# Feed-forward attention normalised after the product with the values, and the experts' matrices loaded one by one

## The diff under test

The probabilities are left unnormalised (after Exp). A second group of sixteen small matmuls, with a matrix of ones and zeros in place of the values, writes the sums of each head beside the outputs in PSUM bank 7, already spread over the head's 8 rows. VectorE takes the reciprocal of these sums (128 x 112) and multiplies the outputs by it. ScalarE's evacuation with the values' bias goes; the bias, multiplied by w_o, is added once to the output bias row. VectorE's sum over the probabilities and its reciprocal (120 x 16) go, and so does GpSimd's product. The first and the second matrix of an expert have semaphores of their own; from expert 2 on, the first is loaded once the other expert's first matrix has been split, and no longer only after the outputs of the expert that had the slot.

```diff
@@ sync, experts
-            def expert(e, u):
-                sp.dma_start(w1r[:, u, :], w1_v[e]).then_inc(m_w[u], 16)
-                sp.dma_start(w2r[:, u], w2_v[e]).then_inc(m_w[u], 16)
+            def first_matrix(e):
+                sp.dma_start(w1r[:, e % 2, :], w1_v[e]).then_inc(m_w[e % 2], 16)
+            def second_matrix(e):
+                sp.dma_start(w2r[:, e % 2], w2_v[e]).then_inc(m_wo[e % 2], 16)
...
             for e in range(2, NE):
-                sp.wait_ge(m_w[e % 2], 32 * (e // 2))
                 sp.wait_ge(m_wl, e - 1)
+                first_matrix(e)
                 sp.wait_ge(m_out, CH * (e - 1))
-                expert(e, e % 2)
+                second_matrix(e)
@@ gpsimd
+            pool.memset(both_ones, 0.0).then_inc(c_ones, 1)
+            pool.wait_ge(c_ones, 1)
+            pool.tensor_copy(both_ones[:, 2 * HD:4 * HD], half_mask[:, :]).then_inc(c_ones, 1)
...
-                j = i - 2
-                if live(j, NT):
-                    pool.wait_ge(c_ri, j + 1)
-                    p = pf[0:QP, u % 2, :].rearrange("p (h j) -> p h j", h=H)
-                    nc.gpsimd.tensor_tensor(p, p, stat(u - 2, HRI, H, QP).unsqueeze(2).broadcast_to([QP, H, NS]),
-                                            ALU.mult).then_inc(c_nrm, 1)
@@ scalar
-                j = i - 3
-                if live(j, NT):
-                    act.wait_ge(c_pv, j + 1)
-                    if past(j, 2):
-                        act.wait_ge(c_wo, j - 1)
-                    nc.scalar.activation(ofT[:, (u - 3) % 2, :], ps[:, 7, 0:TP], ACT.Identity, bias=FV).then_inc(c_o, 1)
@@ vector, body_c, between the subtraction of tile i-1 and the logits of tile i-6
+                j = i - 3
+                if live(j, NT):
+                    w = (u - 3) % 2
+                    dve.wait_ge(c_pv, j + 1)
+                    if past(j, 2):
+                        dve.wait_ge(c_wo, j - 1)
+                    dve.reciprocal(ri[:, w, :], ps[:, 7, 256:256 + TP]).then_inc(c_ri, 1)
+                    dve.wait_ge(c_ri, j + 1)
+                    dve.tensor_tensor(ofT[:, w, :], ps[:, 7, 0:TP], ri[:, w, :], ALU.mult).then_inc(c_o, 1)
@@ vector, end of body_c
-                j = i - 1
-                if live(j, NT):
-                    dve.wait_ge(c_exp, j + 1)
-                    dve.tensor_reduce(stat(u - 1, HSM, H, QP), p.rearrange("p (h j) -> p h j", j=NS), AX.X, ALU.add).then_inc(c_sum, 1)
-                    dve.wait_ge(c_sum, j + 1)
-                    dve.reciprocal(stat(u - 1, HRI, H, QP), stat(u - 1, HSM, H, QP)).then_inc(c_ri, 1)
@@ tensor
-                pe.matmul(ps[0:TP, 3, ROW0:], ones_row, rows[:, :], start=True, stop=True).then_inc(s_prep, 1)
+                pe.matmul(ps[0:TP, 3, ROW0:], ones_row, rows[:, :], start=True, stop=False)
+                pe.matmul(ps[0:TP, 3, ROW0 + D:ROW0 + 2 * D], FV.broadcast_to([D, TP]), w_o[:, :], start=False, stop=True).then_inc(s_prep, 1)
...
-                    pe.wait_ge(c_nrm, j + 1)
+                    pe.wait_ge(c_exp, j + 1)
...
+                    for b in range(2):
+                        for s in range(2):
+                            for g in range(4):
+                                k = 2 * g + s
+                                mm = pe.matmul(ps[32 * g:32 * g + 32, 7, 256 + b * NS:256 + (b + 1) * NS],
+                                               both_ones[:, (1 - s) * 2 * HD:(1 - s) * 2 * HD + 32],
+                                               pfT[0:TP, w, k * QP + 64 * b:k * QP + 64 * b + NS],
+                                               start=(s == 0), stop=(s == 1), tile_position=(0, 32 * g))
```

More of the change, by code:

```diff
@@ L116, in build @@
         ww1 = sb("ww1", [D, HD]); ww2 = sb("ww2", [HD, D])
-        wbf = sb("wbf", [D, 2 * H]); wb_rep = sb("wb_rep", [D, D]); wf_rep = sb("wf_rep", [D, D])
+        wbf = sb("wbf", [D, 2 * H]); wb_rep = sb("wb_rep", [D, D]); wf_rep = sb("wf_rep", [D, D]); both_ones = wb_rep[0:TP, 0:6 * HD]
         delta = sb("delta", [D, 1])
@@ L205, in build @@
         h2s = R1.take(4 * TP).rearrange("p (r n) -> p r n", r=4)
+        ri = R1.take(2 * TP).rearrange("p (r n) -> p r n", r=2)
         xm = R1.take(2 * TP).rearrange("p (r n) -> p r n", r=2)
@@ L209, in build @@
         accT = R1.take(NTOK)
+        R1.restart()
         wtd = R1.take(CW)
@@ L238, in build @@
         b_h = sem("b_h"); b_ht = sem("b_ht"); b_hte = sem("b_hte"); b_rb = sem("b_rb")
-        c_zero = sem("c_zero"); c_hs = sem("c_hs"); c_qkv = sem("c_qkv"); c_q = sem("c_q"); c_km = sem("c_km"); c_vp = sem("c_vp")
-        c_sc = sem("c_sc"); c_mx = sem("c_mx"); c_sub = sem("c_sub"); c_exp = sem("c_exp"); c_sum = sem("c_sum"); c_ri = sem("c_ri")
-        c_nrm = sem("c_nrm"); c_ptr = sem("c_ptr"); c_pte = sem("c_pte"); c_pv = sem("c_pv"); c_o = sem("c_o"); c_wo = sem("c_wo")
+        c_zero = sem("c_zero"); c_ones = sem("c_ones"); c_hs = sem("c_hs"); c_qkv = sem("c_qkv"); c_q = sem("c_q"); c_km = sem("c_km"); c_vp = sem("c_vp")
+        c_sc = sem("c_sc"); c_mx = sem("c_mx"); c_sub = sem("c_sub"); c_exp = sem("c_exp"); c_ri = sem("c_ri")
+        c_ptr = sem("c_ptr"); c_pte = sem("c_pte"); c_pv = sem("c_pv"); c_o = sem("c_o"); c_wo = sem("c_wo")
         c_y = sem("c_y"); c_st = sem("c_st"); c_mv = sem("c_mv"); c_ln = sem("c_ln"); c_rs = sem("c_rs"); c_h = sem("c_h")
@@ L246, in build @@
         m_link = sem("m_link"); m_e = sem("m_e"); m_ew = sem("m_ew"); m_ewt = sem("m_ewt"); m_ewe = sem("m_ewe"); m_b2 = sem("m_b2"); m_ewk = sem("m_ewk"); m_ewb = [sem(f"m_ewb{u}") for u in range(2)]
-        m_b1 = sem("m_b1"); m_acc0 = sem("m_acc0"); m_w = [sem(f"m_w{u}") for u in range(2)]; m_hid = sem("m_hid"); m_relu = sem("m_relu")
+        m_b1 = sem("m_b1"); m_acc0 = sem("m_acc0"); m_w = [sem(f"m_w{u}") for u in range(2)]; m_wo = [sem(f"m_wo{u}") for u in range(2)]; m_hid = sem("m_hid"); m_relu = sem("m_relu")
         m_out = sem("m_out"); m_acc = sem("m_acc"); m_wm = sem("m_wm"); m_wh = sem("m_wh"); m_wl = sem("m_wl");m_wt = sem("m_wt"); f_tr = sem("f_tr"); f_add = sem("f_add")
@@ L330, in _ @@
             w2_v = a[F + "W2"].rearrange("e (c f) d -> e f c d", f=128)
-            def expert(e, u):
-                sp.dma_start(w1r[:, u, :], w1_v[e]).then_inc(m_w[u], 16)
-                sp.dma_start(w2r[:, u], w2_v[e]).then_inc(m_w[u], 16)
-            expert(0, 0)
-            expert(1, 1)
+            def first_matrix(e):
+                sp.dma_start(w1r[:, e % 2, :], w1_v[e]).then_inc(m_w[e % 2], 16)
+            def second_matrix(e):
+                sp.dma_start(w2r[:, e % 2], w2_v[e]).then_inc(m_wo[e % 2], 16)
+            for e in range(2):
+                first_matrix(e)
+                second_matrix(e)
             def weights_of_tokens(e):
@@ L1022, in upper @@
                 u = e % 2
-                dve.wait_ge(m_w[u], 32 * (e // 2) + 32)
+                dve.wait_ge(m_w[u], 16 * (e // 2) + 16)
                 if e >= 2:
@@ L1450, in outputs @@
                 e, c = turn_of(n)
-                pe.wait_ge(m_w[e % 2], 32 * (e // 2) + 32)
+                pe.wait_ge(m_wo[e % 2], 16 * (e // 2) + 16)
                 pe.wait_ge(m_relu, FC * (n + 1))
@@ L1554, in body_c @@
                         pe.wait_ge(c_y, i - 3)
+                    if at(j, 0):
+                        pe.wait_ge(c_ones, 2)
+                    for b in range(2):
[6 more added lines that the diff above has]
+                                               start=(s == 0), stop=(s == 1), tile_position=(0, 32 * g))
                     for b in range(2):
```

## The computation

```python
h = _layernorm(x, ln1_g, ln1_b)
qkv = h @ w_qkv + b_qkv
q, k, v = jnp.split(qkv, 3, axis=-1)          # each B, S, 16, 8
scores = jnp.einsum('bqhd,bkhd->bhqk', q, k) / np.sqrt(DK)
attn = jax.nn.softmax(scores, axis=-1)
o = jnp.einsum('bhqk,bkhd->bqhd', attn, v).reshape(B, S, D)
x = x + o @ w_o + b_o
h = _layernorm(x, ln2_g, ln2_b).reshape(B * S, D)
logits = h @ gate_w + gate_b
topv, topi = jax.lax.top_k(logits, TOPK)
...
hid = jax.nn.relu(jnp.einsum('td,edf->etf', h, W1) + b1[:, None, :])
out_e = jnp.einsum('etf,efd->etd', hid, W2) + b2[:, None, :]
moe = jnp.einsum('etd,te->td', out_e, ew)
return x + moe.reshape(B, S, D)
```

## The kernel as it stood

| what | before |
| --- | --- |
| median of 3 runs | 907.23 us |
| the profiled execution: its time, its span | 910.17 us, 908.2 us |
| busy: TensorE, VectorE, ScalarE, GpSimd | 779.3, 572.8, 266.2, 340.8 us |
| 622 to 656 us (body_c, steady), 34 us: TensorE, VectorE busy, granted clock | 23.30, 29.01 us, 1.00 |
| 656 to 682 us (body_c), 26 us | 21.04, 21.25 us, 0.79 |
| 682 to 712 us (end of body_c, first experts' turns), 30 us | 21.08, 11.72 us, 0.56 |
| 712 to 840 us (experts), 128 us | 126.70, 38.65 us, 1.00 |
| 840 to 852 us, 12 us | 7.90, 0.52 us, 1.00 |
| 852 to 860 us, 8 us | 6.69, 2.95 us, 0.57 |
| twelve matmuls of hidden(n), at 715.63 us and at 853.31 us | 2.43 us, 4.85 us |
| eight matmuls of outputs(n), at 844.89 us and at 858.15 us | 3.02 us, 3.48 us |

### Profiler output for the unedited kernel

The page is one execution under the profiler, slowest core; times in us unless marked ns, Lnnn a source line. Parts: engine busy times, 40 slices in busy tenths (PEclk is TensorE's granted clock), DMA queues, the critical chain, the costliest instruction groups (busy, mean ns, idle before and its releaser), DMA issues. The chain is left out here.

```text
span 908.2 us, 16015 instructions
## 1 busy us (share of the span) xinstructions
PE 779.3 (86%) x6308; PEld 529.1 (58%) x6308; DVE 572.8 (63%) x992; ACT 266.2 (29%) x488; POOL 340.8 (38%) x432
## 2 busy tenths in 40 slices
PE   6979889898998968987989988577677899999796
PEld 3669777655444347964555555355555656776573
DVE  5445988999998965655776774388884322322234
ACT  2900000000000014532443444134444344444241
POOL 7213656666675743830211211434544000000014
PEclk9866999999999998977999999679975899999898
DMA  3000000000000038042878851000000032122101
GB/s 75 1 1 1 1 1 1 0 1 1 0 0 1 0 90 190 23 111 56 193 166 188 192 114 36 1 1 2 2 0 1 1 110 101 64 65 64 64 10 31
DMA packets 27781, 44.48 MB, mean 49 GB/s; under 512 B 12491, under 2 KB 21373, under 8 KB 27715
## 3 DMA queue, kind: packets, MB, share of 16 engines
q1 hardware_dynamic: 27715, 43.56, 19.2%
HBM read 41.66 MB, written 1.89 MB: 48 GB/s over the span
## 5 line engine op out<-in xcount | busy, mean ns | idle before, releaser
L436 POOL TENSOR_TENSOR early<-R 128x128 f32<-128x128 f32 (+6 forms) x112 | 168.8, 1507 | 121.4 <-DVE R L912 116.6
L1269 PE MATMUL ps<-early,head_win 128*128 128x64 f32 (+6 forms) x448 | 136.1, 432 | 13.9 <-DVE R L865 12.9
L1259 PE MATMUL ps<-R,blockones 128*128 128x8 f32 (+54 forms) x440 | 123.7, 408 | 18.1 <-DVE R L841 12.6
L1259 PEld LDWEIGHTS ps<-R,blockones 128*128 128x128 f32 x440 | 78.6, 215 | 59.7 <-DVE R L841 38.7
L1269 PEld LDWEIGHTS ps<-early,head_win 128*128 128x128 f32 x448 | 80.6, 214 | 50.6 <-POOL early L436 18.1
L1458 PE MATMUL ps<-hid,w2r 128*128 128x448 f32 x256 | 102.4, 543 | 1.6 <-DVE qx L1170 0.9
L724 ACT ACTIVATE hid<-ps,b1e 128x448 f32<-128x448 f32 x128 | 76.5, 635 | 85.8 <-PE ps L1445 85.8
L912 DVE TENSOR_TENSOR R<-R 128x16 f32<-128x16 f32 (+54 forms) x110 | 86.8, 790 | 4.0 <-DVE R L906 0.3
L906 DVE TENSOR_TENSOR R<-ps,R 128x16 f32<-128x16 f32 (+54 forms) x110 | 67.7, 615 | 24.1 <-PE ps L1259 23.9
L1458 PEld LDWEIGHTS ps<-hid,w2r 128*128 128x128 f32 x256 | 48.4, 191 | 40.7 <-issue 39.1
L841 DVE TENSOR_TENSOR R<-R 128x16 f32<-128x16 f32 (+54 forms) x110 | 68.7, 625 | 3.8
(11 more groups left out here) (249 smaller groups left out, 1236.0 us busy)
## 6 DMA issues: line engine op xcount, KB each, us to landing
R<-in_ctx SPq DMA_DIRECT2D x16, 1344.0 KB
R<-ewk SPq DMA_DIRECT2D x8, 896.0 KB, 4.4
qtr<-qkeep SPq DMA_DIRECT2D x64, 56.0 KB, 3.9
R<-in_ctx SPq DMA_DIRECT2D x16, 156.0 KB
w1r<-in_L_ffn_W SPq DMA_DIRECT2D x8, 256.0 KB, 2.7
w2r<-in_L_ffn_W SPq DMA_DIRECT2D x8, 256.0 KB, 3.2
res<-in_x SPq DMA_DIRECT2D x1, 896.0 KB, 6.5
qkeep<-qx SPq DMA_DIRECT2D x8, 112.0 KB, 2.2
```

Source lines behind the costliest of these rows:

```text
L436: nc.gpsimd.tensor_tensor(o, K[:, bs, 0:W], Q[:, bs, t:t + 1].broadcast_to([128, HB, W]), ALU.mult).then_inc(s_Tq, 1)
L1259: mm = pe.matmul(ps[:, 2 * half + c, 0:GB * t], blockones[:, :], Tw[:, half, c * GB * t:(c + 1) * GB * t], start=True, stop=True)
L1269: mm = pe.matmul(ps[:, 4 + 2 * half + c, 0:GB * W], head_win[:, (7 - t % T8) * H:(15 - t % T8) * H], Tq[:, half, t % 2, c * GB * W:(c + 1) ...
```

## Timing with the edit

New time over old: 0.9862, so faster.

The changed kernel takes 896.87 us (median of 4 runs, 892.35 to 900.80), the kernel before 908.60 us beside it. The ratio is 0.9862 with a 95% interval of 0.9825 to 0.9899: 1.4% faster, inside the forecast range (899.5 us, 891 to 908). The profiled execution took 892.35 us, the quickest of the four, with a span of 890.6 us (before 910.17 and 908.2), so the two traces differ by more than the medians.

What follows compares the result with a forecast made beforehand. Two places were taken to decide: the feed-forward attention, set by VectorE in steady rounds, and TensorE's stall at the last expert's first matrix. Sum: 907.2 - 8.3 + 0.5 = 899.5 us, range 891 to 908.

Steps and rivals of the forecast that it cites:

- The forecast for it: Last expert's first matrix: loaded an expert earlier, TensorE's whole 5.41 us stall and the half clock after it go, -8.3 us.
- The attention: Feed-forward attention, 16 rounds: longer late rounds against shorter early rounds and last rounds, together about zero (+0.5 us in the sum).
- The rounds that have no logits to wait for: Attention's first rounds: no logits gate them, and VectorE loses sum, reciprocal and the wait for Exp, -5 us.
- The nine rounds behind them: Attention from the seventh round: reciprocal and product before the logits delay projections; round 7.15 us, +6.5, some 3 more at half clock.
- The drain: Attention's last rounds, as the pipeline empties: GpSimd's 1.69 us product and VectorE's sum leave the chain between two Exps, -4 us.
- The reciprocal of 112 columns: VectorE in each attention round: extrapolated from 254 ns at 16 columns and 353 at 32 to 0.85 us.
- The way to the other side: Half clock through most of the attention: TensorE sets all 16 rounds, +1.2 us each, about 918 us; chance of slower 0.06.

## Looking back

### Why the prediction was right

**The main cause** is the time at which one matrix is loaded. Before the change the last expert's first matrix was fetched only when the outputs of the expert two before it were done, and by then TensorE already wanted it: the load was issued at 847.99 us, TensorE stood 5.41 us and then worked at half clock (granted 0.57 from 852 to 860 us). The change fetches the matrix as soon as its buffer has been split, at 818.50 us in its trace. (The buffer meant is the matrix's own: the semaphore counts the split of the expert that had the same slot.) The part from the experts' first outputs to the end fell from 195.9 to 187.6 us: 8.2 us of the 11.7 us by which the median fell. With this load put back to its late place alone, the kernel took 905.28 us instead of 896.87, and this part 195.1 us; the earlier load with the old attention gave 187.6 us. The forecast for it, 5.4 us of stall and 2.9 us of half clock, 8.3 together, was right to 0.1 us by these traces. On the clock, the Trainium skill ("TensorE: Matmul & The Clock Gate", Part 1, "What's actually happening") says that the throttled state is the default and that activity releases it; the traces agree: behind the wait the clock was 0.50 until about 859 us and then 1.00, and in the changed kernel, without the wait, it is 1.00 from 835 to 872 us.

**The attention** was forecast as about zero (the terms add up to +0.5 us) and gave a gain. Its size is known less well than the load's. The traces give 4.7 us, the mean of two with the new attention against two with the old one (131.0 against 135.7 us from the first km to the experts' first outputs). The medians give 3.9 us with the load late (905.28 against 909.85 us, less the 0.7 us of the semaphores), and 1.6 us with the load early (896.87 against 898.48 us, taken at different times), which is not clear of the spread. Term by term, by the means of the traces, where km is VectorE's first instruction of a round:

- The rounds that have no logits to wait for, up to km 6: VectorE loses the sum, its reciprocal and the wait for Exp. Forecast -5, measured -6.6 us (40.72 to 34.15). From km 2 to km 6 the granted clock was 0.93 and 0.92 with the new attention, 0.67 and 0.76 with the old. The forecast had no term for that, and no run separates it.
- The nine rounds behind them: forecast longer, and they were. The step said that the new pair, reciprocal and product, placed before the logits, delays TensorE's projections and leaves VectorE idle until they are done. In the changed kernel's trace VectorE stood 1.4 to 1.8 us before km in each such round, 13.4 us in nine waits, and TensorE 17.3 us in nine waits for the logits. With the logits moved ahead of the pair, and nothing else, the round fell from 6.94 to 5.87 us at best, VectorE's nine waits to 3.4 us and the kernel to 884.25 us, 12.6 us less. That shows the cause. With the ones-matmuls doubled, a round at full clock stayed at 6.94 us, so TensorE's added work isn't it there.
- The size of that term was off: forecast +9.5 us, measured +6.4 (59.2 to 65.6). At full clock a round grew by 0.52 us (6.42 to 6.94), not 0.7. The forecast's round of 7.15 us, less its 1.7 us from the logits' end to km (measured 1.68), leaves 5.45 us from km to the logits' end, and that took 5.26. The rows that it started from give 5.31. Nine times 0.52 us leaves 1.7 of the 6.4 us for the half clock, forecast 3. It came partly as the forecast said, through TensorE's products: VectorE waited for them 0.5 us in these rounds of one trace and 2.7 us in the other. The mis-sized term makes up 3.1 us of the 5.2 between +0.5 and -4.7.
- The drain: without GpSimd's 1.69 us product and VectorE's sum between Exp and the transposes, forecast -4, measured -4.5 us (35.7 to 31.2), although VectorE waited 4.0 us there for TensorE's products in the changed kernel's trace (granted clock 0.79).
- The reciprocal of 112 columns: estimated 0.85 us from the shorter ones (254 ns at 16 columns, 353 at 32), measured 848 ns. It costs 6.2 ns a column. VectorE's two-operand instructions from PSUM beside it took 274 ns at 112 columns and 1,091 at 896, 1.04 ns a column. The Trainium skill ("VectorE: DVE Perf Modes", "First, the fixed hardware budget") says that the reciprocal is an iterated divide with a repeat count of 8. No run here shows that count; the cost of a column is 5.9 times that of the other instructions.

**The number** was nearer than its parts. The sum gave 899.5 us (its terms add up to 899.4), 2.6 above the 896.87 measured, while the attention alone was off by 2 to 5 us. Part of that was taken up by the kernel before, which read 1.4 us higher than the 907.23 that the sum starts from. The forecast also put its larger chance, 0.51, on a change within 1%; the measured 1.4% fell in the class to which it gave 0.43.

**The way to the other side** was a half clock through most of the attention, 918 us. It did not come: the granted clock between km 7 and km 15 was 0.94 against 0.90 before. Single rounds were at half clock in four of the six traces there, in different places. One kernel's time differs by some us from run to run (892 to 901 us for the changed one), and rounds at half clock are the part of that which the traces show.

What stays open: why the clock falls in one round of one execution and not in the same round of another, and so what each part of the attention's gain owes to it. Two traces of each kind are few for that.

### What to carry to other kernels

When work is moved within an engine's in-order program, ask what small instruction now stands behind it and who waits for that one: a 0.15 us addition behind a 1.1 us pair made each round 1.07 us longer here than with the addition first (6.94 against 5.87 us), more than the pair's own change in work. Work that was on the path may have been filling a wait; if it goes, the wait shows, unless something else is put there. For double-buffered loads, look at the turn in which the order of turns changes (the last two experts alternate here): a buffer is free when its last reader is done, not when the whole stage that used it is, and each half of a load deserves its own semaphore (that alone shortened the wait here from 5.41 to 4.70 us).

### What the runs showed of the hardware

A wait of 5.4 us on TensorE cost 8.2 us, as the matmuls behind it ran at half clock for some 5.7 us (853.3 to about 859 us in the trace of before): the twelve matmuls of a turn took 4.85 us instead of 2.43. A wait of 4.70 us, with the load put back late, was followed by half clock too (848.6 to about 854 us). Sixteen small matmuls with 32 columns of weights, written to four column groups in turn, took 0.4 us of a round at full clock (659.71 to 660.13 us) and 0.75 us at half (650.85 to 651.60 us in the kernel with the late load). At full clock they were off the path, as doubling them left the round at 6.94 us.
